# Energies from the Gram matrix of the normed rows in place of keys and queries for every token, with changes to the x buffers, the first routing and the first gathers

### What is the reference?

```python
mod = (silu(c) @ wmod).reshape(B, 6, 1, 1024)      # sa, ca, ga, sb, cb, gb
h = layernorm(x) * (1 + ca) + sa
q, k, v = (h @ Wq), (h @ Wk), (h @ Wv)             # each as (n, heads, tokens, 64)
energy = einsum('nahd,nbhd->nab', q, k)            # here a, b are the heads, summed over tokens and d:
                                                   # q, k have axes (n, head, token, d), so (n, 16, 16)
attention = softmax(energy / 8, axis=2)
out = einsum('nab,nbsd->nasd', attention, v)       # mixes the heads, token by token
out = out.reshape(N, S, HID)                       # heads outermost: a row of out is 16 tokens of one head
x = x + ga * (out @ Wo + bo)
h = layernorm(x) * (1 + cb) + sb
p = softmax(maximum(h @ gate_W + gate_b, 1e-4)); top 2 of 8, weights max(p, 0.1), normed, halved
x = x + gb * sum_over_top2(weight * (h @ expert_W[e] + expert_b[e]))
```

### What was edited?

The 128 normed rows of every tile of a sequence are kept as they are (`HR`), next to their turned form. TensorE adds up the upper half of the Gram matrix of the normed rows, HR^T HR less 2048 times the identity, over the sequence: some blocks as each tile comes (`gram_first`, 2560 columns a tile), the others after the sequence's last tile (`gram_rest`, 2048 columns a tile). ScalarE copies it out as `G`, its lower half is made by transposes (`gram_turn`), `gk` multiplies it with WK (16 steps of 9 matmuls of 512 columns a sequence), and `energy` multiplies that with WQ. For sequence 0 the steps of `gk` and `energy` stand between the tiles of sequence 1; for sequence 1 they follow the first pass. `turn`, `H1T` and the values stay. The loads of WK, WQ, WO, WVT, the wmod columns and the first expert are issued at other places; `sarep` is copied by ScalarE and not VectorE; x1 goes through four `xo` buffers up to tile 25 and through two from then on; the routing of sequence 0 is made between tiles 17 and 24 in place of 18 and 30; and the gathers of sequence 0 wait for that sequence's stores alone.

```diff
-ROW_AT = {8: 2, 13: 3, 19: 4, 22: 5}
-FOLD_AT = 24
+XO_LATE = 26
+XO = [i % (4 if i < XO_LATE else 2) for i in range(NU)]
+XON = [XO[:i + 1].count(b) for i, b in enumerate(XO)]
+ROW2_AT = 9
+GA, GE = 4, 9
...
-    xb = [at(f"xb{i}", [128, HID], F32, SC + 4096 * i) for i in range(3)]
-    t1 = at("t1", [128, HID], F32, SC + 12288)
-    hb = [at(f"hb{i}", [128, HID], BF16, SC + 16384 + 2048 * i) for i in range(2)]
-    ksb = [at(f"ksb{i}", [128, HID], BF16, SC + 20480 + 2048 * i) for i in range(2)]
-    qsb = [at(f"qsb{i}", [128, HID], BF16, SC + 24576 + 2048 * i) for i in range(2)]
...
+    HR = at("HR", [128, NT, HID], BF16, SC)
+    WM4 = [at(f"WM4{i}", [128, NCHUNK, HID], BF16, SC + W16 * i) for i in range(2)]
+    xb = [at(f"xb{i}", [128, HID], F32, 2 * W16 + 4096 * i) for i in range(3)]
+    t1 = at("t1", [128, HID], F32, 2 * W16 + 12288)
...
+    G = at("G", [128, NCHUNK, HID], BF16, WO_AT)
     RE = WO_AT + W16
-    xo = [at(f"xo{i}", [128, HID], F32, RE + 4096 * i) for i in range(2)]
+    xo = ([at(f"xo{i}", [128, HID], F32, RE + 4096 * i) for i in range(2)]
+          + [at(f"xo{i}", [128, HID], F32, 8192 + 4096 * (i - 2)) for i in (2, 3)])
...
+    G_A = [(0, 0, 512, psA[:, 0:512], True), (0, 512, 1024, psA[:, 512:1024], True),
+           (1, 128, 640, psB[:, 0:512], True), (1, 640, 1024, psB[:, 512:896], False),
+           (7, 896, 1024, psB[:, 896:1024], True), (4, 512, 1024, psC[:, 0:512], True)]
+    G_B = [(2, 256, 768, psC[:, 512:1024], True), (2, 768, 1024, psG[:, 0:256], False),
+           (6, 768, 1024, psG[:, 256:512], True)]
+    G_C = [(3, 384, 896, psA[:, 0:512], True), (3, 896, 1024, psA[:, 512:640], False),
+           (5, 640, 1024, psA[:, 640:1024], True)]
+    BANK_A = [(psA[:, 0:512], 0), (psA[:, 512:1024], None), (psB[:, 0:512], 0),
+              (psB[:, 512:1024], 3), (psC[:, 0:512], 0)]
+    BANK_B = [(psC[:, 512:1024], 0), (psG, 2)]
+    BANK_C = [(psA[:, 0:512], 0), (psA[:, 512:1024], 1)]
...
-        def project(i, W, loaded, ps, done):
+        def gram(u, banks, blocks):
+            if u == 0:
+                for ps, pos in banks:
+                    a = 512 if pos is None else 384 - 128 * pos
+                    t.matmul(ps, id128[:], nid[:, a:a + 512], start=True, stop=False)
+            for r, a, b, ps, last in blocks:
+                m = t.matmul(ps, HR[:, u, 128 * r:128 * r + 128], HR[:, u, a:b],
+                             start=False, stop=(u == NT - 1 and last))
+            return m
...
+        def gram_first(i):
             n, u = divmod(i, NT)
-            for k in range(NCHUNK):
-                if i == 0:
-                    t.wait_ge(loaded[k], 16)
-                for h in range(2):
-                    m = t.matmul(halves(ps)[h], H1T[n][:, k, 128 * u:128 * u + 128],
-                                 W[:, k, 512 * h:512 * h + 512],
-                                 start=(k == 0), stop=(k == NCHUNK - 1))
-            m.then_inc(done, 1)
-        def energy(i):
-            n, u = divmod(i, NT)
-            t.wait_ge(s_q, i + 1)
-            if i == NT:
-                t.wait_ge(v_mid, 1)
-            for b in range(8):
-                m = t.matmul(psG[:, 0:128], qsb[i % 2][:, 128 * b:128 * b + 128],
-                             ksb[i % 2][:, 128 * b:128 * b + 128],
-                             start=(u == 0 and b == 0), stop=(u == NT - 1 and b == 7))
+            t.wait_ge(v_ln, LN * (i + 1))
+            if i == 0:
+                t.wait_ge(v_nid, 3)
+                t.wait_ge(v_rep, 2)
+                t.wait_ge(s_rep, 2)
+            elif u == 0:
+                t.wait_ge(s_g, GE)
+            m = gram(u, BANK_A, G_A)
+            if u == NT - 1:
+                m.then_inc(t_ga, 1)
+        def gram_rest(n, c):
+            us = range(4 * c, 4 * c + 4)
+            if c == 0:
+                if n == 0:
+                    t.wait_ge(v_row, 1)
+                else:
+                    t.wait_ge(s_t, 2 * NCHUNK)
+                    t.wait_ge(v_mid, 1)
+            for u in us:
+                gram(u, BANK_B, G_B)
+            if c == 0:
+                t.wait_ge(s_g, GE * n + 1)
+            for u in us:
+                gram(u, BANK_C, G_C).then_inc(t_gb, 1)
+        def gram_turn(n, g):
+            i = NCHUNK - 2 - g
+            if g == 0:
+                t.wait_ge(s_g, GE * (n + 1))
+            if n == 0:
+                t.wait_ge(s_T, NT + 2 * g + 1)
+            elif g == 0:
+                t.wait_ge(v_mid, MID)
+            else:
+                t.wait_ge(s_gt, NCHUNK - 1 + g)
+            for j in range(i + 1, NCHUNK):
+                m = t.transpose(psT[:, 128 * (j - i - 1):128 * (j - i)],
+                                G[:, i, 128 * j:128 * j + 128], id128[:])
+            m.then_inc(t_gt, 1)
+        def gk(n, w):
+            i, h = NCHUNK - 1 - w // 2, w % 2
+            x = 2 * NCHUNK * n + w
+            ps = halves(psC)[1] if n == 0 else halves(psC)[w % 2]
+            if w == 0:
+                t.wait_ge(s_g, GE * (n + 1))
+                if n == 0:
+                    t.wait_ge(d_wk, 16)
+                else:
+                    t.wait_ge(v_row, 2)
+            elif n == 0:
+                t.wait_ge(s_t, w)
+            elif w >= 2:
+                t.wait_ge(s_t, x - 1)
+            if i < NCHUNK - 1 and h == 0:
+                t.wait_ge(s_gt, (NCHUNK - 1) * n + NCHUNK - 1 - i)
+            for j in range(NCHUNK):
+                t.matmul(ps, G[:, j, 128 * i:128 * i + 128], halves(WK[:, j, :])[h],
+                         start=(j == 0), stop=False)
+            t.matmul(ps, idS[:], halves(WK[:, i, :])[h], start=False, stop=True).then_inc(t_t, 1)
+        def energy(n, w):
+            i, h = NCHUNK - 1 - w // 2, w % 2
+            t.wait_ge(s_t, 2 * NCHUNK * n + w + 1)
+            if n == 0 and w == 0:
+                t.wait_ge(d_wq, 16)
+            for b in range(4):
+                c = 512 * h + 128 * b
+                m = t.matmul(psG[:, 0:128], WQ[:, i, c:c + 128],
+                             tsb[w % 2][:, 128 * b:128 * b + 128],
+                             start=(w == 0 and b == 0), stop=(w == 2 * NCHUNK - 1 and b == 3))
...
-        turn(0)
-        for i in range(NU):
-            if i + 1 < NU:
-                turn(i + 1)
-            t.wait_ge(s_T, i + 1)
-            if i == 0:
-                t.wait_ge(v_rep, 4)
-            else:
-                t.wait_ge(s_k, i)
-            project(i, WK, d_wk, psA, t_k)
-            if i:
-                energy(i - 1)
-            project(i, WQ, d_wq, psB, t_q)
-            if i in ROW_AT:
-                mod_row(ROW_AT[i])
-            if i == NT + 1:
+        for i in range(NT):
+            turn(i)
+            gram_first(i)
+            if i == ROW2_AT:
+                mod_row(2)
+        for c in range(4):
+            gram_rest(0, c)
+        for w in range(NT):
+            turn(NT + w)
+            if w % 2 == 0 and w // 2 < NCHUNK - 1:
+                gram_turn(0, w // 2)
+            gk(0, w)
+            if w:
+                energy(0, w - 1)
+            gram_first(NT + w)
+        energy(0, NT - 1)
+        for c in range(4):
+            gram_rest(1, c)
+            if c == 1:
                 mid_sel(0)
-            if i == NT + 2:
-                mid_att(0)
-            if i >= FOLD_AT:
-                fold(0, i - FOLD_AT)
-        energy(NU - 1)
+        mid_att(0)
+        mod_row(3)
+        for w in range(NT):
+            if w % 2 == 0 and w // 2 < NCHUNK - 1:
+                gram_turn(1, w // 2)
+            gk(1, w)
+            if w:
+                energy(1, w - 1)
+            if w % 2:
+                fold(0, w // 2)
+        energy(1, NT - 1)
+        mod_row(4)
         for v in range(NT):
...
-            if a == 20:
+            if a == 19:
                 ranks(0)
-            if 22 <= a < 30:
-                table(0, a - 22)
+            if 21 <= a < 25:
+                table(0, 2 * (a - 21))
+                table(0, 2 * (a - 21) + 1)
...
+            if i:
+                ln_stats(i)
+            ln_norm(i)
+            if i == ROW2_AT + 1:
+                mod_row(2)
+        energies(0)
+        block_diagonal(0)
+        mod_row(3)
+        for k in range(8):
             folded(0, k)
+        mod_row(4)
         energies(1)
         block_diagonal(1)
+        mod_row(5)
...
+            if i == 17:
+                choose(0)
             if i == 18:
-                choose(0)
-            if i == 20:
                 place(0)
-            if 21 <= i < 29:
-                onehot(0, i - 21)
-            if i == 30:
+            if 19 <= i < 23:
+                onehot(0, 2 * (i - 19))
+                onehot(0, 2 * (i - 19) + 1)
+            if i == 24:
                 finish(0)
...
+        def gram_first_out(n):
+            s.wait_ge(t_ga, n + 1)
+            if n:
+                s.wait_ge(t_t, 2 * NCHUNK)
+            gram_out(OUT_A)
+        def gram_rest_out(n):
```

(184 more changed lines are left out.)

144 lines of the change are left out of this document (87 added, 57 removed).

### What does the profiler show before the change?

One profiled execution on the slowest core, in us unless ns is written; L12 is line 12 of the kernel. 1 busy time (PEld: TensorE's weight loads), 2 busy tenths in 40 slices (PEclk: granted clock), 3 DMA queues, 4 the chain that ended last, 5 costly groups with the idle time before them and its releaser, 6 DMA issues.

```text
span 1178.2 us, 16775 instructions; the slowest of 8 cores (1171.4 to 1178.2 us)
## 1 busy us (share of the span) xinstructions
PE 973.3 (83%) x5558; PEld 460.5 (39%) x5558; DVE 547.5 (46%) x801; ACT 313.7 (27%) x420; POOL 228.5 (19%) x200
## 2 busy tenths in 40 slices
PE   3359999999999985699954586299789989989994
PEld 0025544545554532244421343145334434444441
DVE  0166565465621244588668988554123223222221
ACT  2013433343336622244321111211112212222220
POOL 3100000000000010000000000223356455555552
PEclk9989999999999997899977788599999999999997
DMA  9999254554313089855596444845598889888897
GB/s 213 247 218 204 78 92 103 111 109 102 86 20 53 1 152 202 173 179 173 152 190 147 134 154 160 179 81 102 112 163 166 158 142 180 165 160 162 166 172 115
DMA packets 59614, 167.19 MB, mean 142 GB/s; under 512 B 8064, under 2 KB 8064, under 8 KB 59536
## 3 DMA queue, kind: packets, MB, share of 16 engines
q0 software_dynamic: 35888, 95.03, 47.8%
q1 hardware_dynamic: 23648, 71.10, 19.8%
HBM read 132.11 MB, written 67.65 MB: 170 GB/s over the span
## 4 chain that ended last, share of the span: by engine, by line
DMA 38%; PE 38%; DVE 10%; issue 8%; SPq 2%; ACT 1%; POOL 1%; DVEq 0%; POOLq 0%; ACTq 0%
DMA out<-ysb,idx 25%; PE psA L358 9%; PE psB L358 9%; DMA xo<-x 6%; DMA WM<-wmod 4%; PE psC L418 3%; PE psA L418 2%; DVE xo L724 2%; PE psB L418 2%; PE psA L531 2%; DVE ffst L727 2%; DMA hg<-h2scr,idx 2%; PE psB L436 2%; DVE t L721 1%; PE psA L436 1%
## 5 line engine op out<-in xcount | busy, mean ns | idle before, releaser
L1089 POOL DMA_INDIRECT out<-ysb,idx x78 | 124.0, 1590 | 193.2 <-DMA out<-ysb,idx 155.2
L531 PE MATMUL psA<-EXP,hgT 128*128 x624 | 148.4, 393 | 1.9 <-ACT hgT L1049 1.6
L531 PE MATMUL psB<-EXP,hgT 128*128 x624 | 141.0, 379 | 0.6
L913 DVE SCALAR_TENSOR_TENSOR ysb<-psA,wsl,gb 128x1024 f32<-128x1024 f32 x39 | 50.1, 1283 | 155.3 <-PE psA L536 124.3
L358 PE MATMUL psA<-WK,H1T 128*128 128x512 bf16 x512 | 117.3, 383 | 0.0
L358 PE MATMUL psB<-WQ,H1T 128*128 128x512 bf16 x512 | 115.7, 379 | 0.0
L913 DVE SCALAR_TENSOR_TENSOR ysb<-psB,wsl,gb 128x1024 f32<-128x1024 f32 x39 | 50.1, 1284 | 129.1 <-PE psB L536 111.8
L1063 POOL DMA_DIRECT2D EXP<-expw x8 | 7.0, 886 | 445.5 <-PE psC L418 168.8
L531 PEld LDWEIGHTS psA<-EXP,hgT 128*128 128x128 bf16 x624 | 61.7, 101 | 72.3 <-issue 12.1
L531 PEld LDWEIGHTS psB<-EXP,hgT 128*128 128x128 bf16 x624 | 59.6, 98 | 65.9 <-issue 1.8
L1076 POOL DMA_INDIRECT hg<-h2scr,idx x78 | 77.3, 990 | 38.2 <-issue 19.4
(11 more groups left out here) (166 smaller groups left out, 1202.4 us busy)
## 6 DMA issues: line engine op xcount, KB each, us to landing
xb<-x SPq DMA_DIRECT2D x32, 512.0 KB, 6.1
xo<-x SPq DMA_DIRECT2D x32, 512.0 KB, 5.3
EXP<-expw POOLq DMA_DIRECT2D x8, 2048.0 KB, 38.4
out<-xo SPq DMA_DIRECT2D x32, 512.0 KB, 3.6
WM<-wmod SPq DMA_DIRECT2D x16, 512.0 KB, 28.2
WMB<-wmod POOLq DMA_DIRECT2D x4, 2048.0 KB, 21.1
h2scr<-h2b SPq DMA_DIRECT2D x32, 256.0 KB, 5.6
WK<-wk POOLq DMA_DIRECT2D x8, 256.0 KB, 20.4
```

Source lines behind the costliest of these rows:

```text
L531: t.matmul(halves(y)[h], hgT[i % 3][:, k, :], pieces[w][0], start=(k == 0), stop=False)
L913: v.scalar_tensor_tensor(ysb[i % NYS], psAB[i % 2], wsl[n][:, j:j + 1], gb2[n], ALU.mult, ALU.mult).then_inc(v_y, 1)
L1089: g.indirect_dma_start(dout[n], bass.IndirectOffsetOnAxis(idx[n][:, j:j + 1], 0), ysb[i % NYS], None, compute_op=ALU.add).then_inc(d_y[n], 16)
```

### How fast was the old version?

| | us |
|---|---|
| median of 3 runs | 1182.57 (1181.72 to 1184.0) |
| the profiled execution's own time | 1179.77 |
| its span on the slowest core | 1178.2 |
| spans of the 8 cores | 1171.4 to 1178.2 |
| granted TensorE clock, share of full, by core | 0.913 to 0.934 |
| PE busy | 973.3 (83%) |
| DVE busy | 547.5 (46%) |
| ACT busy | 313.7 (27%) |
| POOL busy | 228.5 (19%) |

### Faster or slower?

Run time went down by 5.0%.

| | before | after |
|---|---|---|
| median of 4 runs, us | 1182.8 | 1132.17 |
| ratio of the comparable runs | | 0.9501, 95% interval 0.9473 to 0.953 |
| profiled execution, us | 1179.77 | 1125.49 |
| its span on the slowest core, us | 1178.2 | 1123.9 |
| mean span of the 8 cores, us | 1174.0 | 1115.7 |

The kernel is 5% faster, 59 us by the ratio, which puts it at 1124 us. In two of its four runs, and in most runs of the experiments, some cores are granted a lower clock (0.81 for about 160 us where there is a trace) and end 20 us or more later; the ratio leaves such runs out, the median does not, and stages are compared on cores without it.

The account below looks back on a forecast made before the run. It took TensorE to bound the first pass before and VectorE after; gains of 45 + 25 + 12 + 6 = 88 us gave 1094 us, 8 times in 10 between 1066 and 1126.

Parts of the forecast that it names:

- The first pass becomes bound by VectorE and wins about 45 us: First pass: without keys and queries VectorE becomes the limit instead of TensorE; values start near 307 in place of 353 us.
- The front was put at 8 us: Start of first pass: early weight loads moved behind wmod let the first tile come some 8 us sooner, at about 70.
- A tile was put at 5.06 us: First pass: VectorE needs 5.06 us a tile, so 32 tiles take 162 us, about 10 more for other delays.
- The exposed tail is 65 us: After the first pass, ending near 242: sequence 1's gram_rest 14 us, gk 31, energy and other work about 18.
- Four buffers win 25 us in the first tiles of the second pass: Second pass, first five tiles: single x loads landing after 13 us overlap with four buffers; about 25 us gained.
- Another 12 us in the later tiles: Second pass, later tiles, where VectorE is nearly full: overlapping x loads gain about 12 us more.
- 6 us between the last tile and the first scatter: After the second pass: with gathers early only sequence 1's routing remains, some 24 of 32 us; about 6 gained.
- The way to a slower end: Weight loads hold tiles at 8.5 us, tail at half clock, expert loads eat second pass's gain: near 1260; slower given 0.05.

### Why was the prediction right, and where its sizes were not?

The main cause of the measured gain: keys and queries for every token are no longer computed, and the first pass, which TensorE had set, runs at VectorE's pace. Its tiles take 172.4 us in place of 253.3, and 54.1 us of the 80.9 won come back as work that now stands exposed behind the last tile. The time to the first normed tile (the front) is 26.1 us shorter besides, and all of it together brings the values forward by 53.0 us, from 353.3 to 300.3. With the loads at the front left old in both kernels the values start 38 us earlier by the Gram form alone, with the new front in both 41 us. The new order of the early loads adds 12 to 15 us. Of the second pass and what follows four x buffers bring about 9 us; the early routing and the first gathers bring nothing.

- **The first pass becomes bound by VectorE and wins about 45 us.** Right: 53.0 us. Two sizes under it were off, and partly cancelled. The front was put at 8 us and gives 26.1 at the first normed tile, for WK and WQ no longer land beside wmod; with the old front put back in the changed kernel, though, the tiles themselves took 10 us less (a wait of 10 us for x was gone), so that 15 us of it reach the values. The kernel with keys could use 12 only: there the first queries waited for WQ until 76.4 us. A tile was put at 5.06 us, from one interval of the trace in which VectorE had waited 0.65 us for ScalarE's root and the step behind it; undisturbed it is 4.43. The tiles, put at 172 us with the seam between the sequences and slow loads, took 172.4: less for a tile, and more for waits (10.0 us for x, 6.7 at the seam).
- **The exposed tail is 65 us** (242 to 307; the terms named for it, 14, 31 and 18, add up to 63). It is 78.8. VectorE was done at 223 us in the mean, TensorE with the tiles' own Gram and `gk` work only at 233. At the seam `gram_rest` of sequence 0 had held TensorE from 142.0 to 157.1 us while VectorE went on from 145.7 (one core); in sequence 1 a tile with its step of `gk` costs TensorE 3.7 us and VectorE 4.4 to 4.5, so it caught up only in part, and the backlog of 10 us goes on top of a tail of 67.
- **Four buffers win 25 us in the first tiles of the second pass.** This is the term that failed. They won 13.9 there against before, and with two buffers put back the changed kernel lost 13.1 there. That the loads overlap was right, and the waits for x of 30.3 us up to tile 5 went; the sum left out the stores of h2, which took 15 to 17 us and for whose two buffers VectorE now waited 15.1 us. Loads and stores were long because the DMA engines were full while four experts load (share 1.00 before, 1.03 after), not because of the buffers: a load of x took 12.5 us before, 12.8 with four buffers and 12.4 with two put back, and with the four expert loads spread over twelve tiles 6.5, a store of h2 6.1, at a share of 0.80. The stretch then fell by another 7.3 us, and 4.3 came back in the tiles behind it. The Trainium skill, page "DMA: Bandwidth & Descriptors", section on queues, rings and completion order, says that each DMA engine takes turns between the queues that have work for it; the trace agrees as far as it goes, loads of x took 13 us beside an expert's load and 5 us in the median.
- **Another 12 us in the later tiles.** They got 15 us longer (norm 15 to norm 31: 163.7 to 178.7). With the routing at its old places they take 160.6, 3.1 us won: VectorE is busy for 133 to 134 us of them before and after, and waited only 8.7 us for x before, so earlier loads had less than the 12 to win. The early routing brings three loads (expert 7, half of expert 0, the first gathers) into the tiles that have two buffers again, with 14 to 17 us of waits for x. With expert 7 alone loaded later the waits for x stayed, beside the half expert and the gathers and beside the moved load; the 1.9 us won are within what differs between executions. Which of the three loads costs how much stays open.
- **6 us between the last tile and the first scatter.** 12.4, but this and the point above are one account: with the routing at its old places the pass was 18.1 us shorter and the hand-over 16.9 us longer.
- **Left out of the sum:** the last modulation row had stood inside the first pass and now stands among the values of sequence 0, 3.6 us of the 4.0 that these became longer.
- **The way to a slower end** (tiles held at 8.5 us by the weight loads, and the tail at half clock, 1260 us) did not come. Its price is a wrong sum: values 113 us later, and the second pass's gain eaten, is about 1295; 1260 has that gain of 37 us still in it. What was seen: one wait for x of 10 us in the first pass, and a granted clock of 0.97 from 237 to 303 us, nearly all of it 2.4 GHz. The clock did fall to 0.72 in the mean from 48 to 138 us, where TensorE was busy 43 of 90 us, but there VectorE, which set the pace, waited for TensorE only 4.0 us, at the modulation row.

The forecast gain of 88 us was 59: the first pass gave 8 more and the hand-over to the scatters 6 more, the values cost 4 that were not in the sum, and the second pass was put at 37 and gave none. That 1124 us lies inside the stated 1066 to 1126 is in part luck: it is 30 us from the forecast and 2 from the edge, and without the two terms that gave more it would lie outside. The median of all four runs, 1132.17, does.

### What carries over to other kernels?

Price a rewrite that takes work from the limiting engine by the next engine's time for the stage, and then add what can only run after the last tile with the backlog at that moment. More buffers hide the length of a load, but do not shorten it where the DMA engines are full: the wait moves to the next buffer pair, here the stores'. Spreading the large loads shortened the transfers, and gave back more than half of it in the tiles behind. Before counting a gain at a hand-over, look at what the earlier work pushes into the stage before it.

### What did the runs show of the hardware?

In one execution each of five of the experiments, two to six cores show a granted clock of 0.81 for about 160 us in all, always neighbouring pairs of cores (2 and 3, 4 and 5, 6 and 7). It is neither of the two levels, 1.2 and 2.4 GHz. It began at 262 to 279 us, 5 to 9 us into `gk` of sequence 1, and the values of sequence 0 took 80.3 us in place of 68.0. The profiled executions of the kernel before and of the one with only its early loads moved show it on no core, though TensorE was busy there for some 270 us on end; that these two are free of it is not shown, for without a trace some of their executions had cores at a mean clock down to 0.78. One such core, windows of 42, 38 and 60 us (span of the window, busy times of PE, PEld, DVE, ACT, POOL, clock, DMA share, GB/s):

```profile
220.00:262.00 42.00, 37.80 (x252) 20.85 (x250) 6.38 (x13) 13.52 (x23) 2.63 (x3) 1.00 0.66 109
262.00:300.00 38.00, 38.00 (x242) 20.55 (x241) 7.36 (x7) 11.28 (x18) 0.00 (x0) 0.82 0.47 75
300.00:360.00 60.00, 59.16 (x266) 25.19 (x265) 14.60 (x19) 24.45 (x42) 1.62 (x2) 0.81 0.42 75
```

The Trainium skill, page "TensorE: Matmul & The Clock Gate", section "Seeing it yourself", tells of such a third state at 13/16 of the clock, 81.2%, and that it takes a whole die. The size agrees; here it took pairs of cores, and others of the same die ran the same stretch at full clock. What sets it off was not tried.
